# Expert stage of a graph and mixture-of-experts layer: operands split elsewhere, routing weight moved, two batches kept in SBUF

### Which function is being tuned?

```python
# graph part, 5 layers, per batch
m = h @ weight[l];  agg = A.T @ m;  h = gru_cell(agg, h, w_ih, w_hh, b_ih, b_hh)
x = x + h * mask
# expert part
z = layernorm(x)
logits = mean(z, axis=1) @ Wr + br
rw = softmax(logits); rw = softmax(rw * scale(rw))          # scale: capacity over expected load, at most 1
top_w, top_i = top_k(rw, 2); top_w = softmax(top_w)
y = sum_k top_w[k] * (gelu(z @ W1[e_k] + b1[e_k]) @ W2[e_k] + b2[e_k])
x = x + layernorm(y + z) * gamma + beta
```

### Which lines change?

- In the last pair of the graph stage all eight experts' matrices are loaded, split by ScalarE and VectorE (one 128x512 instruction each per expert, one expert in each of eight slots), and stored split in `w_split_dram`. The expert stage fetches the parts and splits no matrix.
- The routing weight is put on the activations: as the scale of ScalarE's rounding, and by `scalar_tensor_tensor` in place of `tensor_tensor` in VectorE's rest.
- Beta is added to x by GpSimd in the graph stage; gamma and beta are loaded as 128-partition tiles at the start.
- Batches 0 and 1 are loaded, and batch 0 transposed and split, before the graph stage ends. A batch's tokens are loaded once, not twice. The last two batches' tokens and x stay in SBUF and are not stored.
- The two largest are taken before the second softmax (which keeps the order), and batch 0's matrices are fetched from that index at once.
- The loops over batches are unrolled, there are four result tiles in place of two, and normalization of a batch comes one unit later.

```diff
@@ sync, graph stage, last pair
+def expert(p, l, q):
+    e = SLOTS * (l - 1) + q
+    sp.wait_ge(we_split, e + 1)
+    sp.dma_start(we_raw[q % 2][:, 0:F], W1_rows[bass.ds(e * P, P), :]).then_inc(we_loaded[q % 2], 16)
+    sp.dma_start(we_raw[q % 2][:, F:2 * F].rearrange("p (c d) -> p c d", d=D),
+                 W2_rows[bass.ds(e * F, F), :].rearrange("(c p) d -> p c d", p=P)).then_inc(we_loaded[q % 2], 16)
...
+            for i in range(2):
+                sp.dma_start(z_tok[i], batch(z_dram, i)).then_inc(z_loaded[i], 16)
@@ gpsimd, graph stage
+        nc.gpsimd.tensor_tensor(xbuf[lane][:], xbuf[lane][:], beta_all[:].unsqueeze(1).to_broadcast([P, KB, D]), ALU.add).then_inc(x_beta_added, 1)
...
+            pool.dma_start(w_split_dram[bass.ds(2 * i + r, 1)].rearrange("o p l s f -> (o p) l s f"), exact(we_parts[r])).then_inc(we_stored, 16)
@@ tensor, end of the graph stage
+    pe.wait_ge(z_loaded[0], 16)
+    for h in range(2):
+        pe.wait_ge((cand_done, pre_done)[h], S_PAIR * PAIRS)
+        for k in range(HK):
+            tr = nc.tensor.transpose((ps_hn, ps_in)[h][:, k * P:(k + 1) * P], z_tok[0][:, h * HK + k, :], ident[:])
+        tr.then_inc(zt_done, 1)
@@ scalar and vector, split_expert, once in each of eight slots
+        nc.scalar.activation(we_parts[r][:, :, 0, :], we_raw[r].rearrange("p (l f) -> p l f", l=2), ACT.Copy).then_inc(we_hi_done, 1)
...
+        nc.vector.tensor_tensor(parts[:, :, 1, :], we_raw[r].rearrange("p (l f) -> p l f", l=2), exact(parts[:, :, 0, :]),
+                                ALU.subtract).then_inc(we_split, 1)
@@ sync, expert stage
-    sp.wait_ge(dve_step, 14)
-    gather((0, 0))
+    sp.wait_ge(dve_step, 8)
+    first = [sp.value_load(top_i[0:1, k:k + 1], min_val=0, max_val=E - 1) for k in range(TOP_K)]
+    for layer in range(2):
+        for k in range(TOP_K):
+            fetch(0, k, layer, first[k])
...
+def fetch(b, k, layer, e):
+    done = (w1_loaded, w2_loaded)[layer][b % 2][k]
+    sp.dma_start(exact(w_sel[b % 2][:, k, layer]), w_split_dram[e][:, layer]).then_inc(done, 16)
@@ gpsimd, expert stage
-    split_first_weights(bt), add_beta(bt, h)
+    for b in range(LAST_B):
+        times_gamma(b, 0)
+        deviations(b, 1)
+        add_x(b, 0)
...
@@ tensor, expert stage
+    pe.wait_ge(dve_step, 15)
+    for f in range(FB):
+        mm = nc.tensor.matmul(ps_sel[:, f * C:(f + 1) * C], b1_sb[:, f * P:(f + 1) * P], oh_T[:], start=True, stop=True)
+    mm.then_inc(pe_step, 1)
+    first_product(0, 0)
+    pe.wait_ge(dve_step, 22)
...
-        pe.wait_ge(w1_split, 2 * number(bt) + k + 1)
+        pe.wait_ge(w1_loaded[b % 2][k], 16 * (b // 2 + 1))
@@ scalar, expert stage
-    nc.scalar.activation(g_hi[u % 4][:], act_out[u % 4][:], ACT.Copy).then_inc(g_hi_done, 1)
+    nc.scalar.activation(g_hi[u % 4][:], act_out[u % 4][:], ACT.Copy, scale=top_w_all[:, k * B + b:k * B + b + 1]).then_inc(g_hi_done, 1)
...
-    if u in (1, 2) and not last:
-        round_first_weights(following(bt), u - 1)
-        round_second_weights(following(bt), u - 1)
@@ vector, expert stage
-    nc.vector.tensor_tensor(g_lo[u % 4][:], act_out[u % 4][:], exact(g_hi[u % 4][:]), ALU.subtract).then_inc(g_split, 1)
+    nc.vector.scalar_tensor_tensor(g_lo[u % 4][:], act_out[u % 4][:], top_w_all[:, k * B + b:k * B + b + 1],
+                                   exact(g_hi[u % 4][:]), ALU.mult, ALU.subtract).then_inc(g_split, 1)
...
-    if u in (3, 4) and not last:
-        split_second_weights(following(bt), u - 3)
...
-    if u == 0 and not is_first(bt):
-        apply_norm(previous(bt), 0)
-    if u == 4 and not is_first(bt):
-        apply_norm(previous(bt), 1)
+    if u == 1 and b > 0:
+        apply_norm(b - 1, 0)
+    if u == 5 and b > 0 and not last:
+        apply_norm(b - 1, 1)
```

More of the change, by code:

```diff
@@ L81, in build_gnn_ffn @@
         b1_sb, b2_sb = sb("b1_sb", [E, F]), sb("b2_sb", [E, D])
-        gb_row = sb("gb_row", [1, 2, D])
+        gamma_all, beta_all = sb("gamma_all", [P, D]), sb("beta_all", [P, D])
+        a_mat = [sb(f"a_mat{n}", [P, KB, N], F32R) for n in range(2)]
+        a_next = sb("a_next", [P, CHUNKS, N], U8)
+        a_raw = sb("a_raw", [P, 2, N])
+        z_tok = [a_raw[:, i].rearrange("p (k d) -> p k d", d=D) for i in range(2)]
+        zT_hi, zT_lo = a_mat[0][:, 0, :], a_mat[0][:, 1, :]
+        z_loaded = [sem(f"z_loaded{i}") for i in range(3)]
+        zt_done, zt_hi_done, zt_split = sem("zt_done"), sem("zt_hi_done"), sem("zt_split")
         params_loaded, wr_scaled = sem("params_loaded"), sem("wr_scaled")
@@ L278, in pair @@
                         weights(0, 1, S_PAIR * p + 2)
[L279 to L282, removed]
+                        if last:
+                            sp.wait_ge(a_compared, CHUNKS * PAIRS)
+                        with sp.Fori(1, 1 + SPLIT_LAYERS if last else LAST) as l:
+                            fill = expert if last else chunk
+                            fill(p, l, 0)
+                            fill(p, l, 1)
                             weights(1, l, S_PAIR * p + SLOTS * l)
-                            if not last:
-                                chunk(p, l, 2)
-                                chunk(p, l, 3)
+                            fill(p, l, 2)
+                            fill(p, l, 3)
                             weights(0, l + 1, S_PAIR * p + SLOTS * l + 2)
+                        if last:
+                            for l in range(1 + SPLIT_LAYERS, LAST):
+                                weights(1, l, S_PAIR * p + SLOTS * l)
+                                weights(0, l + 1, S_PAIR * p + SLOTS * l + 2)
+                            sp.wait_ge(we_split, E + 2)
+                            sp.wait_ge(x1z_stored, 64)
+                            for i in range(2):
+                                sp.dma_start(z_tok[i], batch(z_dram, i)).then_inc(z_loaded[i], 16)
                         if not last:
@@ L324, in _ @@
                     pair(PAIRS - 1, True)
[L325 to L328, removed]
                 @block.gpsimd
@@ L656, in slot @@
                         nc.scalar.activation(gate_z[h][:], ps_z[:], ACT.Sigmoid, bias=bias_rz[:, 1:2]).then_inc(z_act, 1)
+                        if last and edge == "" and not isinstance(l, int):
+                            split_expert(l, q)
                         if edge == "head" and q < 2:
@@ L673, in pair @@
                         slot(p, 0, 3)
-                        with act.Fori(1, LAST) as l:
+                        with act.Fori(1, 1 + SPLIT_LAYERS if last else LAST) as l:
                             for q in range(SLOTS):
-                                slot(p, l, q)
+                                slot(p, l, q, "", last)
+                        if last:
+                            for l in range(1 + SPLIT_LAYERS, LAST):
+                                for q in range(SLOTS):
+                                    slot(p, l, q, "", last)
                         for q in range(SLOTS):
@@ L775, in _ @@
                     nc.scalar.activation(warm[:], ones[0:1, 0:1], ACT.Exp)
+                    for h in range(2):
+                        act.wait_ge(zt_done, h + 1)
+                        nc.scalar.activation(zT_hi[:, half(h)], (ps_hn, ps_in)[h][:], ACT.Copy).then_inc(zt_hi_done, 1)
                 @block.vector
@@ L885, in pair @@
                         slot(p, 0, 3, "", last)
-                        with dve.Fori(1, LAST) as l:
+                        with dve.Fori(1, 1 + SPLIT_LAYERS if last else LAST) as l:
                             for q in range(SLOTS):
                                 slot(p, l, q, "", last)
+                        if last:
+                            for l in range(1 + SPLIT_LAYERS, LAST):
+                                for q in range(SLOTS):
+                                    slot(p, l, q, "", last)
                         for q in range(SLOTS):
@@ L1001, in _ @@
                     half_stats(3)
+                    for h in range(2):
+                        dve.wait_ge(zt_hi_done, h + 1)
+                        nc.vector.tensor_tensor(zT_lo[:, half(h)], (ps_hn, ps_in)[h][:], exact(zT_hi[:, half(h)]), ALU.subtract).then_inc(zt_split, 1)
                     dve.wait_ge(sums_done, 1)
@@ L1022, in build_gnn_ffn @@
             yT = [sb(f"yT{h}", [P, HW]) for h in range(2)]
-            res = [sb(f"res{h}", [P, HK, D]) for h in range(2)]
+            res = [sb(f"res{n}", [P, HK, D]) for n in range(RES)]
             stat6b = sb("stat6b", [P, HK, 6])
@@ L1067, in build_gnn_ffn, with tokens, residual_x, wait_tokens @@
             block = phase2.enter_context(nc.Block())
[L1070 to L1084, removed]
+            LAST_B = B - 1
+            STORED = B - 2
+            def tokens(b):
+                return z_tok[b % 3] if b < STORED else xn[b - STORED]
+            def residual_x(b):
+                return x_res[b % 2] if b < STORED else xbuf[b - STORED]
+            def wait_tokens(eng, b):
+                if b < STORED:
```

(186 more changed lines are left out.)

379 lines of the change are left out of this document (129 added, 250 removed).

### What did one profiled run look like?

The page is one execution under the profiler, slowest core; times in us unless marked ns, Lnnn a source line. Parts: engine busy times, 40 slices in busy tenths (PEclk is TensorE's granted clock), DMA queues, the critical chain, the costliest instruction groups (busy, mean ns, idle before and its releaser), DMA issues. The chain is left out here.

```text
span 857.5 us, 12679 instructions
## 1 busy us (share of the span) xinstructions
PE 798.3 (93%) x3711; PEld 650.7 (76%) x3711; DVE 659.3 (77%) x1388; ACT 461.0 (54%) x729; POOL 290.8 (34%) x298
## 2 busy tenths in 40 slices
PE   5999999999999999999999999999999969787783
PEld 3778888888788888887888887888888867665662
DVE  6878677788877677888777678866766666999897
ACT  3634444586444445853444478544444328887872
POOL 2454000007860000188400002820000042788886
PEclk9999999999999999999999999999999967999997
DMA  9661222312522322244232231321001028464433
GB/s 302 249 203 68 92 86 92 117 53 82 184 92 69 108 92 92 61 123 143 83 110 72 87 110 43 92 69 37 18 18 37 1 74 249 137 178 137 122 90 95
DMA packets 75441, 89.30 MB, mean 104 GB/s; under 512 B 4421, under 2 KB 57111, under 8 KB 75415
## 3 DMA queue, kind: packets, MB, share of 16 engines
q1 hardware_dynamic: 71654, 78.48, 28.7%
q0 software_dynamic: 2880, 10.49, 4.1%
q10 hardware_dynamic: 880, 0.04, 0.1%
HBM read 74.44 MB, written 14.55 MB: 104 GB/s over the span
## 5 line engine op out<-in xcount | busy, mean ns | idle before, releaser
L427 PE MATMUL ps_agg<-a_mat,nat_hi 128*128 128x512 f32 x608 | 237.8, 391 | 0.0
L427 PE MATMUL ps_agg<-a_mat,nat_lo 128*128 128x512 f32 x608 | 236.7, 389 | 0.0
L427 PEld LDWEIGHTS ps_agg<-a_mat,nat_hi 128*128 128x128 f32 x608 | 114.2, 188 | 23.6
L427 PEld LDWEIGHTS ps_agg<-a_mat,nat_lo 128*128 128x128 f32 x608 | 114.2, 188 | 23.5
L669 ACT ACTIVATE hT_hi<-hT 128x512 fp32r<-128x512 f32 x62 | 39.2, 632 | 140.6 <-DVE hT L872 140.6
L830 DVE SCALAR_TENSOR_TENSOR cand<-ps_hn,bias_hh,cand 128x512 f32<-128x512 f32 x78 | 58.5, 750 | 72.8 <-ACT cand L638 72.3
L337 POOL DMA_DIRECT2D x_dram<-xbuf x6 | 5.6, 941 | 315.0 <-DVE xbuf L796 315.0
L654 ACT ACTIVATE cand<-cand,bias_ih 128x512 f32<-128x512 f32 x78 | 56.6, 725 | 91.1 <-DVE cand L833 91.1
L638 ACT ACTIVATE cand<-ps_r,bias_rz 128x512 f32<-128x512 f32 x78 | 53.7, 688 | 80.5 <-PE ps_r L445 79.4
L880 DVE TENSOR_TENSOR hT_lo<-hT,hT_hi 128x512 fp32r<-128x512 f32 x62 | 45.1, 727 | 44.2 <-ACT hT_hi L669 44.2
L445 PE MATMUL ps_in<-agg_hi,w_cur 128*128 128x512 f32 x160 | 69.5, 434 | 0.0
(11 more groups left out here) (235 smaller groups left out, 1813.1 us busy)
## 6 DMA issues: line engine op xcount, KB each, us to landing
a_raw<-in_adj_dram SPq DMA_DIRECT2D x50, 512.0 KB, 3.4
w_cur<-wc_dram SPq DMA_DIRECT2D x38, 384.0 KB, 3.7
a_next<-in_adj_dram SPq DMA_DIRECT2D x8, 512.0 KB, 8.6
xbuf<-in_x_dram POOLq DMA_DIRECT2D x8, 512.0 KB, 4.5
z_in<-z_dram SPq DMA_DIRECT2D x8, 512.0 KB, 4.3
w_raw<-in_L_ffn_W_dram SPq DMA_DIRECT2D x32, 128.0 KB, 2.2
z_res<-z_dram SPq DMA_DIRECT2D x8, 512.0 KB, 4.7
x_res<-x_dram SPq DMA_DIRECT2D x8, 512.0 KB, 5.9
```

What stands on the lines that cost most here:

```text
L427: mm = nc.tensor.matmul(ps_agg[h][:], part[lane][:, k, :], a_mat[lane][:, k, half(h)], start=(k == 0 and part is nat_hi), stop=(k == KB - ...
```

### How long did it take before?

| | |
|---|---|
| time, median of 3 (range) | 859.53 us (858.78 to 860.76) |
| the profiled execution | 859.19 us, its span 857.5 us |
| busy, share of the span | PE 93%, DVE 77%, ACT 54%, POOL 34% |
| graph stage | 0 to 702 us |
| expert stage | 702 us to the end; its first product starts at 712.0 us |

### What did the forecast say?

VectorE was taken to set the expert stage's pace (busy 18.39 us of 20); gains of 16.5 us in batches, 4 at the start and 1 at the end, less 0.5 in the graph stage, made 21 us: 838.5 us, range 830 to 847.

### Did it help?

The kernel now needs 1.2% less time.

| | before | after |
|---|---|---|
| time, median of four (range) | 859.88 us (858.78 to 860.76) | 849.93 us (848.31 to 851.41) |
| ratio, 95% interval | | 0.9884 (0.9872 to 0.9897) |
| span of the profiled execution | 857.5 us | 846.7 us |

What follows compares the result with a forecast made beforehand.

Steps and rivals of the forecast that it cites:

- VectorE sets the pace of the expert stage, and the batches gain 16.5 us: Expert stage: without matrix rests (1.4 us) and with less GpSimd interference (0.8 us), a batch takes 2.2 us less.
- The scaled form of the activations' rest gives nearly nothing back: Expert stage: VectorE's scaled rest of activations was to give back nearly nothing of the batches' gain.
- The graph stage costs 0.5 us: Graph stage: eight added splits mostly fit into idle time of VectorE and ScalarE; 0.5 us charged.
- The stage starts 4 us sooner: Start of expert stage: index one softmax sooner, parts ready and batch 0 transposed bring it 4 us forward.
- The end gains 1 us: End of the kernel: fewer late instructions on VectorE should give 1 us.
- The rival by which it would be slower: Last-pair splits and transfers delay TensorE 2 us a slot; scaled rest takes back expert gain: about 864 us; slower 0.04.

### Why the prediction missed

The main cause of the 10 us is this: the eight batches run 17.6 us faster, mostly because GpSimd no longer adds beta and splits matrices beside VectorE, which sets the pace there. With GpSimd's share of that work alone put back, the kernel took 862.36 us, slower than before the change, and the batches ran 12.5 us longer; with VectorE's matrix rests alone put back it took 852.60 us, and the batches ran 4.0 us longer; with both, 17.2 us. Some 7.7 us were given back elsewhere: 4.4 in the graph stage and 3.3 at the end. Against the forecast the batches gained 1.1 us more, while the graph stage, the start of the expert stage and the end were 3.9, 3.7 and 4.3 us worse; that is, within a microsecond, how 21 us became 10.

These costs are measured by adding work to the changed kernel. The kernel before paid for it differently: there VectorE was idle for 16.1 us of its 130.2 in the batches, 8.1 of them waiting for the deviations that GpSimd computes. With all of that work put back, but the normalization still one unit later, it was idle for 4.6 us of 129.8 and its instructions were longer instead. What the later normalization and the scaled rest are worth alone was not measured; together with the rest that stayed changed they came out at 0.4 us.

- **VectorE sets the pace of the expert stage, and the batches gain 16.5 us: the pace right, the sum close at 17.6 us, its parts wrong, so close by luck.** The forecast gave 1.4 us a batch to VectorE's own matrix rests and 0.8 us to less interference from GpSimd and no wait for deviations. Measured over seven batches, the matrix rests alone are 0.6 us a batch and GpSimd's work alone 1.8. The duration of a disturbed instruction is not its cost: when the matrix rests came back at 994 ns each, the activations' rests fell from about 790 to 743 ns and the normalization from 514 to 455 (means over 80 us).
- **The scaled form of the activations' rest gives nearly nothing back: not borne out.** A rest with no GpSimd instruction beside it takes 0.74 us in place of 0.69, and the mean in the batches is 791 ns in place of 741: 0.4 us a batch. ScalarE's rounding with a scale from a tile takes 725 ns in place of 631. The page "ScalarE: Activation LUTs" of the Trainium skill (section "What ACT_TABLE_LOAD costs") gives about 93 ns for each scale or bias that is a pointer; the trace agrees, with 94. This cost, too, is inside the net 17.6 us.
- **The graph stage costs 0.5 us: failed, 4.4 us, the largest single loss.** The forecast looked only at the eight added splits of the experts' matrices, and those cost nothing: ScalarE's update gates keep their distance through all eight slots. It put the beta add on GpSimd at nothing without a reason. That add runs when a pair changes, where TensorE waits for VectorE, and it and the steps it shifts stretched VectorE's instructions from 0.66 and 0.69 us to 1.70 and 2.05. With this add alone left out, the kernel took 842.37 us and the graph stage was 6.2 us shorter, which is 1.9 us shorter than before the change: that kernel has a stretched instruction of VectorE of its own at each of the first two changes of the pairs, 1.77 us at the first. The beta add was not removed from the kernel but moved, from a place where it disturbed VectorE to another where it did.
- **The stage starts 4 us sooner: failed, 0.3 us.** The parts were there sooner, the first product 2.7 us sooner counted from the last update gate. But the first rest of activations now stands behind a copy of the mixed second bias, 1.80 us of waiting, and four normalizations of 1.11 us in all, and the bias is made behind a first product at a granted clock near half (0.52 in the stretch from 700 to 720 us, so mostly the 1.2 GHz level, where matmuls of 512 columns take 0.63 us and not 0.39; before the change it was 0.57, little better). This is read from the timeline, and no run moves the bias. The forecast followed TensorE's first product and not VectorE's queue, though VectorE was named as the limit.
- **The end gains 1 us: failed, it loses 3.3 us.** The last stores stand behind a store that waits for an addition of GpSimd, which beside VectorE takes 3.40 us. With the order of the stores changed alone, the end came 1.8 us sooner and the kernel took 848.31 us. Most of the other 1.5 us is, by the timeline, that addition itself, which ends 1.1 us after VectorE's last instruction.
- **The rival by which it would be slower** named the transfers and splits of the last pair, and they cost nothing. Its other half, a scaled rest slowed beside GpSimd until the gain of the batches is gone, did not come either. But GpSimd beside VectorE is what the forecast should have carried through every stage, not only the one where it helped.

### What carries over to other kernels?

Count a GpSimd instruction as a cost of VectorE wherever it overlaps one of the kinds that were stretched here (elementwise with both inputs in SBUF, and the normalization of 128x128), and ask where moved work will run before booking it as gone: two adds of GpSimd at a pair change, 2.4 to 2.8 us each, cost 3.1 us of the kernel at each of the first two changes. To price an instruction in a contended stretch, take it out or put it back and measure the stretch; its mean duration, and that of its neighbours, moves with the overlap. When the first work of a stage comes sooner, follow the queue of the engine that sets the pace, and at the end, what the last stores queue behind.

### What did the runs show of the hardware that was not expected?

GpSimd's added work, about 4.5 us a batch by its rows in that run (two adds of 1.53 us and two rests of 0.73), lengthened a batch by 1.8 us while VectorE had nothing more to do. The same add of 128x512 of GpSimd took 1.28 us in the kernel before (the mean of nine, 740 to 820 us) and 3.40 us beside VectorE's final sums: either side can be the one that is held up. VectorE's instructions with an input in PSUM kept their time: while the rests of activations and the normalization moved, the mean of the residual addition from PSUM stayed between 676 and 682 ns, whether GpSimd had its added work or not. So did the statistics of the normalization, 274 to 298 ns each in every run, though they read SBUF.
